# One stage for the constants and the first projection of a four-layer fp32 kernel

### Which function is being tuned?

```python
def L0(x, domain_id, ...):                      # x (B=4, S=1024, D=512), A=128, E=16
    hidden = gelu(x @ down_W.T + down_b)
    idx = clip(domain_id, 0, E - 1)             # one expert per batch
    out = hidden @ expert_W[idx].T + expert_b[idx]
    hidden = where(valid, out, hidden) + domain_emb[idx]
    x = hidden @ up_W.T + up_b + x
    return layernorm(x) * ln_gamma + ln_beta
def L1(x, theta, phi):                          # lanes (0,1) turned by theta, (2,3) by phi, per batch
    ...
def L2(x, mask, timestep, bias, ...):
    emb = silu(sin_emb(timestep)) @ W_ada + b_ada
    scale, shift = split(emb)
    x = layernorm(x) * (1 + scale) + shift
    q, k, v = x @ Wq + bq, x @ Wk + bk, x @ Wv + bv
    ...                                         # attention with bias and mask, then a feed-forward
def L3(x, gate, ...):                           # causal attention, feed-forward, gated residual
    q, k, v = of layernorm(x) * gamma1 + beta1
    ...
```

### Which lines change?

`constants` is gone: its loads and arithmetic are part of `front`. The four experts are fetched from HBM by an index in a register, where all 16 were loaded and summed with one-hot factors. The tables of rotation, scale and shift are made as rows on 4 partitions, written to DRAM, and read back broadcast to 128 partitions, in two parts (batch 0, batches 1 to 3). y has two buffers, and block n-1 is transposed during the up products of block n, ahead of its 12 products. The transposed input xt has one buffer in `front` in place of two. The products go through three PSUM banks and four output places, in `front` and in `project`. Both stages share `projection`, whose wait terms change with it. The loads of `front` are issued in another order.

```diff
             with ExitStack() as memory:
-                self.constants(memory)
                 self.front(memory)
...
+        OUTS = 4
+        out_h = sb("out_h", [P, OUTS, TB], F32)
+        out_l = sb("out_l", [P, OUTS, TB], F32)
...
-        BANKS = (6, 7)
+        BANKS = (5, 6, 7)
...
-            if 2 <= i < 10:
-                pe.wait_ge(taken, 8 * n + i - 1)
+            if 3 <= i < 11:
+                pe.wait_ge(taken, 8 * n + i - 2)
             else:
-                need(pe, values_out, 4 * n + (i - 9 if i >= 10 else i - 1))
-            out = psum[:, BANKS[i % 2], :]
+                need(pe, values_out, 4 * n + (i - 10 if i >= 11 else i - 2))
+            out = psum[:, BANKS[i % 3], :]
...
-        y = sb("y", [P, TT, D])
+        y = sb("y", [P, 2, TT, D])
...
+                # sync engine, prologue
+                for dst, src in ((ids_i, "domain_id"), (steps_i, "timestep")):
+                    sp.dma_start(dst[:, :], ins[src].partition_broadcast(P)).then_inc(indices_in, DMA)
...
+                weights.load(sp, 0)
+                load_transposed(0)
...
+                sp.wait_ge(index_made, 1)
+                for b in range(B):
+                    chosen_row = sp.value_load(index[0:1, b:b + 1], min_val=0, max_val=E - 1)
+                    sp.dma_start(expert_raw[:, b, :], ins["L0_expert_W"][bass.ds(chosen_row, 1), :, :]
+                                 .rearrange("e a o -> a (e o)")).then_inc(experts_in, DMA)
...
+                load_rows(0)
+                weights.load(sp, 1)
+                load_transposed(1)
...
+                sp.dma_start(w_ada[:, :, :], ins["L2_W_ada"].rearrange("(c p) n -> p c n", p=P)).then_inc(ada_in, DMA)
+                sp.wait_ge(rotation_made, 8)
+                sp.wait_ge(beta_made, 4)
+                sp.dma_start(table_rows[:, 0:3 * D], rows[0:B, 0:3, :].rearrange("b k d -> b (k d)")
+                             ).then_inc(rotation_out, DMA)
+                sp.wait_ge(rotation_out, DMA)
+                for i, batches in enumerate((slice(0, 1), slice(1, B))):
+                    sp.dma_start(tables[:, batches, 0:3, :].rearrange("p b k d -> p b (k d)"),
+                                 table_rows[batches, 0:3 * D].partition_broadcast(P)).then_inc(rotation_in[i], DMA)
+                weights.load(sp, 2)
+                weights.load(sp, 3)
+                sp.wait_ge(ada_made, 2)
...
+                # tensor engine, one block
+                def iteration(pe, n, b, half, project):
+                    up_product(n, 0)
+                    up_product(n, 1)
+                    if project:
+                        turn(n - 1, 1 - half)
+                    up_product(n, 2)
+                    up_product(n, 3)
+                    if not project:
+                        ada_product()
+                    if follows(n, 1):
+                        down_product(n + 1)
+                    if project:
+                        project(0)
+                    if follows(n, 1):
+                        expert_product(n + 1, b if half + 1 < BPS else b + 1)
+                    if project:
+                        for k in range(1, 12):
+                            project(k)
...
+                # vector engine, one block
+                    take(0)
+                    take(1)
+                    if project:
+                        split_turned(n - 1)
+                    take(2)
+                    take(3)
+                    variance(0)
+                    if project and follows(n, 1):
+                        split_hidden(n + 1)
+                    low(0)
+                    inverse_deviation(0)
+                    if isinstance(n, int) and n < 2:
+                        dve.wait_ge(rotation_in[n], DMA)
+                    rotate(0, 1)
+                    if first:
+                        weights.low_parts(dve, 2)
+                        take_ada()
+                    elif follows(n, 1):
+                        split_mixed(n + 1, b_next)
+                    rotate(1, 2)
+                    low(3)
...
+                    variance(1)
+                    low(7)
+                    inverse_deviation(1)
...
+                    for t in range(TT):
+                        apply(t)
...
-                            mm = pe.transpose(psum[:, 4 + c % 2, P * t:P * (t + 1)], rows[:, half, t, P * c:P * (c + 1)],
+                            mm = pe.transpose(psum[:, 3 + c % 2, P * t:P * (t + 1)], rows[:, half, t, P * c:P * (c + 1)],
```

More of the change, by code:

```diff
@@ L1283, in projection @@
             w[name] = self.split_tensor(memory, f"w{name}{layer}", [P, DC, D])
-        xt = [(sb(f"xt_h_{i}_", [P, DC, TB], F32R), sb(f"xt_l_{i}_", [P, DC, TB], F32R)) for i in range(2)]
         qk_bias = sb("qk_bias", [P, 2 * DC])
-        out_h = sb("out_h", [P, 2, TB], F32)
-        out_l = sb("out_l", [P, 2, TB], F32)
+        with ExitStack() as stack:
+            early = {name: stack.enter_context(self.nc.sbuf_tensor(f"early_{name}", early[name], F32)) for name in early}
+        xt = [(sb(f"xt_h_{i}_", [P, DC, TB], F32R), sb(f"xt_l_{i}_", [P, DC, TB], F32R)) for i in range(xt_slots)]
+        xt = [xt[i % xt_slots] for i in range(2)]
+        OUTS = 4
+        out_h = sb("out_h", [P, OUTS, TB], F32)
+        out_l = sb("out_l", [P, OUTS, TB], F32)
         out_v = sb("out_v", [P, 2, D], F32)
@@ L1292, in projection @@
         values_out = sem("values_out")
-        qk_stored = [sem(f"qk_stored{i}") for i in range(2)]
+        qk_stored = [sem(f"qk_stored{i}") for i in range(OUTS)]
         v_stored = [sem(f"v_stored{i}") for i in range(2)]
         xt_low = sem("xt_low")
-        BANKS = (6, 7)
+        BANKS = (5, 6, 7)
         qk, v = self.qk[layer], self.v[layer]
@@ L1364, in sp_end @@
         def sp_end(sp):
+            for i in range(OUTS):
+                sp.wait_ge(qk_stored[i], 4 * DMA * 2 * NB)
             for i in range(2):
-                sp.wait_ge(qk_stored[i], 4 * DMA * 4 * NB)
                 sp.wait_ge(v_stored[i], DMA * 2 * NB)
@@ L1378, in front @@
     def front(self, memory):
-        nc, ins, psum, ident = self.nc, self.ins, self.psum, self.ident
+        nc, ins, psum, ident, ident16 = self.nc, self.ins, self.psum, self.ident, self.ident16
         sb = lambda name, shape, dt=F32: memory.enter_context(nc.sbuf_tensor(name, shape, dt))
         sem = self.sem
-        proj = self.projection(memory, 0)
+        tables = sb("tables", [P, B, 5, D])
+        OWN, OTHER, BETA, SCALE, SHIFT = range(5)
+        expert_h, expert_l = sb("expert_h", [P, B, A], F32R), sb("expert_l", [P, B, A], F32R)
+        expert_bias = sb("expert_bias", [P, B])
         down = self.split_tensor(memory, "down", [P, DC, A])
         up = self.split_tensor(memory, "up", [P, D])
-        weights = proj.weights = Weights(self, [
-            [(ins["L0_down_WT"].rearrange("(c p) a -> p c a", p=P), *(part[:, :, :] for part in down), 1.0),
-             (ins["L0_up_WT"], *(part[:, :] for part in up), 1.0)]] + proj.weight_groups("L2_"))
         x_t = sb("x_t", [P, DC, TB])
@@ new lines, in front @@
+        proj = self.projection(memory, 0, 1, {"w_ada": [P, DC, 2 * D], "b_ada": [P, 2 * D], "gamma": [P, D],
+                                              "beta": [P, D], "table_rows": [P, 5, D]})
+        w_ada, b_ada, gamma, beta, rows = (proj.early[name] for name in ("w_ada", "b_ada", "gamma", "beta", "table_rows"))
+        table_rows = nc.dram_tensor("table_rows_out", [B, 5 * D], F32, kind="Internal").ap()
+        weights = proj.weights = Weights(self, [
+            [(ins["L0_down_WT"].rearrange("(c p) a -> p c a", p=P), *(part[:, :, :] for part in down), 1.0),
+             (ins["L0_up_WT"], *(part[:, :] for part in up), 1.0)]] + proj.weight_groups("L2_"))
@@ L1404, in front @@
+        ada_done, ada_made = sem("ada_products"), sem("ada_made")
+        rotation_out, ada_out = sem("rotation_out"), sem("ada_out")
+        rotation_in, ada_tables_in = [sem(f"rotation_in{i}") for i in range(2)], [sem(f"ada_in{i}") for i in range(2)]
+        expert_made, expert_biased = sem("expert_made"), sem("expert_biased")
         x_t_in, rows_in = sem("x_t_in"), sem("x_rows_in")
@@ L1442, in schedule, with load_transposed @@
                 with eng.Fori(1, B - 1) as i:
                     body(eng, i)
-                i, n = B - 1, (B - 1) * BPS
-                front(eng, n + 1, i, 1, lambda k: project(eng, n, i, 0, k))
-                for k in range(12):
-                    project(eng, n + 1, i, 1, k)
+                body(eng, B - 1)
+                final(eng, lambda k: project(eng, NB - 1, B - 1, BPS - 1, k))
             @block.sync
             def _(sp):
+                def load_transposed(n):
+                    need(sp, x_low, n)
+                    sp.dma_start(x_t[:, :, :], ins["x_T"].rearrange("(c p) t -> p c t", p=P)[:, :, bass.ds(n * TB, TB)]
+                                 ).then_inc(x_t_in, DMA)
@@ new lines, in iteration, with final @@
```

(229 more changed lines are left out.)

503 lines of the change are left out of this document (205 added, 298 removed).

### Where does the old version spend its time?

One profiled execution on the slowest core, in us unless ns is written; L12 is line 12 of the kernel. 1 busy time (PEld: TensorE's weight loads), 2 busy tenths in 40 slices (PEclk: granted clock), 3 DMA queues, 4 the chain that ended last, 5 costly groups with the idle time before them and its releaser, 6 DMA issues. The chain is left out here.

```text
span 4488.1 us, 79949 instructions
## 1 busy us (share of the span) xinstructions
PE 4038.0 (90%) x25192; PEld 3023.6 (67%) x25192; DVE 2638.9 (59%) x5402; ACT 2086.5 (46%) x3807; POOL 1726.7 (38%) x1570
## 2 busy tenths in 40 slices
PE   2677889999999997999999798788988969999999
PEld 1565656666666665888888676665555548888887
DVE  6776658888888884333333233287887854333332
ACT  2222258888788883111111122288887842111111
POOL 3122158888888882222222100055555521111111
PEclk6888989999999998999999899899999989999999
DMA  3456599999899983000010177633232330010000
GB/s 129 162 197 212 208 343 340 328 343 332 316 338 329 329 276 130 29 29 29 29 41 26 58 265 263 243 110 120 103 133 95 141 134 31 29 31 29 29 29 19
DMA packets 388257, 713.33 MB, mean 159 GB/s; under 512 B 32292, under 2 KB 184356, under 8 KB 387752
## 3 DMA queue, kind: packets, MB, share of 16 engines
q1 hardware_dynamic: 387880, 708.80, 44.7%
HBM read 515.73 MB, written 192.95 MB: 158 GB/s over the span
## 5 line engine op out<-in xcount | busy, mean ns | idle before, releaser
L772 POOL TENSOR_TENSOR bias<-bias,mask 128x1024 f32<-128x1024 f32 x384 | 813.2, 2153 | 6.9 <-DMA bias<-bias 4.7
L2175 DVE TENSOR_TENSOR ff_act_l<-ff_act_full,ff_act_h 128x512 fp32r<-128x512 f32 x256 | 220.0, 859 | 993.6 <-POOL ff_act_h L2143 993.6
L2110 ACT ACTIVATE ff_act_full<-psum,ff_b 128x512 f32<-128x512 f32 x256 | 176.6, 690 | 1244.2 <-PE psum L92 1244.2
L665 DVE CUSTOM_DVE_ANT_0 shifted<-psum,bias 128x1024 f32<-128x1024 f32 x512 | 620.6, 1212 | 58.8 <-PE psum L597 48.4
L2143 POOL TENSOR_SCALAR ff_act_h<-ff_act_full 128x512 fp32r<-128x512 f32 x256 | 162.8, 636 | 1239.4 <-ACT ff_act_full L2110 1239.3
L719 ACT ACTIVATE weights<-shifted,least 128x1024 f32<-128x1024 f32 x512 | 589.9, 1152 | 90.3 <-DVE least L665 81.7
L607 PE MATMUL psum<-ident,weights 128*128 128x128 f32 x4096 | 557.7, 279 | 8.1 <-issue 4.7
L607 PEld LDWEIGHTS psum<-ident,weights 128*128 128x128 f32 x4096 | 445.6, 141 | 162.5 <-issue 137.1
L1236 POOL TENSOR_SCALAR normal<-weights,inverse 128x896 f32<-128x896 f32 (+7 forms) x512 | 381.9, 749 | 341.1 <-DVE inverse L1157 246.6
L1182 ACT ACTIVATE weights<-shifted,least 128x896 f32<-128x896 f32 (+7 forms) x512 | 397.0, 776 | 96.7 <-DVE least L1138 83.5
L1138 DVE CUSTOM_DVE_ANT_0 shifted<-psum,ahead 128x896 f32<-128x896 f32 (+7 forms) x512 | 381.5, 746 | 72.0 <-PE psum L1057 42.9
(11 more groups left out here) (215 smaller groups left out, 7218.5 us busy)
## 6 DMA issues: line engine op xcount, KB each, us to landing
bias<-bias SPq DMA_DIRECT2D x512, 512.0 KB, 5.8
k_stack<-k_stack_rows SPq DMA_DIRECT2D x128, 512.0 KB, 7.1
q_stack_rows<-out_h SPq DMA_DIRECT2D x128, 256.0 KB, 2.5
q_stack_rows<-out_l SPq DMA_DIRECT2D x128, 256.0 KB, 2.6
k_stack_rows<-out_h SPq DMA_DIRECT2D x128, 256.0 KB, 2.5
k_stack_rows<-out_l SPq DMA_DIRECT2D x128, 256.0 KB, 2.6
q_pair<-q_stack_rows SPq DMA_DIRECT2D x64, 512.0 KB, 6.4
q_stack<-q_stack_rows SPq DMA_DIRECT2D x64, 512.0 KB, 6.9
```

The costliest lines, as they stand in the source:

```text
L665: dve.tensor_tensor_reduce(out=shifted[:, u % 2, :], in0=psum[:, bank:bank + 2, :].rearrange("p b n -> p (b n)"), in1=bias[:, u % RING, :] ...
L772: pool.tensor_tensor(bias[:, u % RING, :], bias[:, u % RING, :], mask[:, tile, :], ALU.add).then_inc(summed, 1)
```

### How long did it take before?

| what | before |
|---|---|
| median of three runs | 4490.02 us |
| profiled execution, time | 4489.92 us |
| profiled execution, span | 4488.1 us |
| mean granted TensorE clock | 0.956 |
| PE busy (share of span) | 4038.0 us (90%) |
| DVE busy | 2638.9 us (59%) |
| ACT busy | 2086.5 us (46%) |
| POOL busy | 1726.7 us (38%) |
| granted clock in 50 to 100, 100 to 150, 250 to 300 us | 0.57, 0.64, 0.94 |

### Faster or slower?

The edit saved 3.2% of the run time.

The changed kernel takes 4341.82 us (median of four runs, 4337.43 to 4345.04) against 4488.31 us for the kernel before: the ratio is 0.9676, with a 95% interval of 0.966 to 0.9693. The profiled execution's span falls from 4488.1 to 4343.3 us, by 144.8 us.

| stretch | before, us | after, us | difference |
|---|---|---|---|
| start to the first transposes of y | 133.9 | 96.1 | -37.8 |
| first to last transposes of y, 7 periods | 417.5 (59.6 each) | 353.8 (50.5 each) | -63.7 |
| last transposes to the first matmul of biased attention | 53.7 | 51.3 | -2.4 |
| biased attention and feed-forward, to the first row load of `project` | 1938.6 | 1938.6 | 0 |
| `project`, to the first score product of causal attention | 364.5 | 341.6 | -22.9 |

A forecast was written before the change was run, and what follows sets the result against it. The prediction took the chain filling the first stage and the period of its 8 blocks as the bounds. Savings of 78 (period), 39 (start) and 3 us (later projection) sum to 120 us, giving 4370 us, range 4335 to 4408.

The forecast's parts named there:

- The start: Front of the first stage: first transposes of y at 95 us instead of 133.90, 39 us saved.
- The period: First stage's blocks of 512 tokens: VectorE sets about 48.5 us instead of about 59.7, saving 78 us over 7 periods.
- VectorE's wait before out_l: First stage: VectorE stands 70.0 us before out_l, on ScalarE and so on PE, each waiting for the other inside one block.
- TensorE's wait for the expert product: First stage's period: PE waits 45.5 us in 6 expert products for low parts that VectorE makes.
- The later projection stage: Later projection: PE's 22.9 us loss to the transposed input's low part hardly changes; 3 us saved in bank and store waits.

### Why was the prediction right in its total and wrong in two of its terms?

The forecast was 4370 us with a range of 4335 to 4408; the kernel took 4341.82 us. The largest part of the gain is the first stage's shorter period: seven periods fell from 417.5 to 353.8 us, 63.7 of the 144.8 us by which the profiled span fell. With y put back into one buffer alone (VectorE then splits the turned block before it takes the next rows) the period rose from 50.5 to 55.1 us, 32.1 us in seven, and the kernel to 4375.34 us; with the third PSUM bank taken away alone it rose to 53.8 us, 22.8 us in seven, and the kernel to 4365.73 us. These two are the main cause. The start gave 37.8 us, `project` 22.9 us, causal attention 17.2 us, all else 3.2 us.

The forecast gain was 120 us: 78 from the period, 39 from the start, 3 from `project`. That the total came out near is partly luck. The period gave 14 us less and `project` 20 us more, which nearly cancel, and the 17 us of causal attention stood in no term.

**The start: right.** The prediction put the first transposes of y at 95 us instead of 133.9; they came at 96.1. It went as described: the down product needs only x, its weights and one split, and starts at 17.72 us instead of 78.45, where the barrier and the sum over 16 experts stood before. From there to the transposes it takes 78.4 us where it took 55.5, so 22.9 us are given back. In this chain three of the four experts are chosen ahead of the first mixed part (28.5 to 36.0 us), VectorE waits 2.4 us for wk, whose load comes late, and 2.6 us for the mixed part of the second block, and it is held by GpSimd (below). The parts of the start were not undone one by one.

**The period: mis-sized by 2 us in each block.** The prediction said that VectorE sets the new period at about 48.5 us, 41 of work and 7 of waits, and counted 78 us. It became 50.5 us and 63.7 us. VectorE's work did not change, 296.8 us in seven periods before and 296.1 after. Its idle time before its groups fell from 119.7 to 57.3 us, or from 17.1 to 8.2 in each, which is nearly the whole gain; 42 of work and 8 of waits are both a little over the forecast. Taking y's second buffer away raises VectorE's wait for the turn from 11.9 to 27.1 us and adds 23.0 us of waits for stores, and the period follows. With two banks its idle time is 80.0 us. So the parts named in the prediction are the ones that count. The turn of block n-1 during block n was not undone by itself.

That VectorE alone sets the period is not shown. TensorE is busy longer than VectorE, 312.1 of the 353.8 us (326.4 of 417.5 before; its mean granted clock rose from 0.89 to 0.94). Followed back from the last transposes of y, from each instruction to what released it in the profile, a period of 50.6 us holds about 24 us of TensorE and 19 us of VectorE: the two still wait for each other.

The prediction also took VectorE's wait before out_l as a wait for ScalarE "and so on PE". Of the 162.8 us that ScalarE stood before out_h in the seven old periods, 82.3 were for TensorE and 80.5 for stores of q and k to land, which the prediction does not name.

**TensorE's wait for the expert product: read as a cost, and only a symptom.** The prediction named first the 45.5 us in which TensorE stood before the expert product. They did vanish, down to 1.6 us. But with the down and expert products put back to their late place the kernel took 4347.29 us, no measurable difference: the wait stays at 1.7 us and TensorE waits for the rows y instead. TensorE waits for VectorE either way, and moving its products earlier only moved the wait.

**The later projection stage: the term that was mis-sized.** The prediction counted 3 us there for bank and store waits; it is 22.9 us. It read TensorE's idle time, which the profile puts down to the low part of the transposed input (22.9 us, and it stays at 23.0) and, with 7.7 us, to out_l. It did not read ScalarE's row, which waited 114.1 us for stores to land before it could reuse an output place. With two places put back the stage took 368.6 us instead of 341.6 and the kernel 4369.09 us; with four places alone in the old kernel the stage fell from 364.5 to 336.3 us and the kernel from 4492.5 to 4442.88 us. The bank is worth nothing there: 341.3 us without it. The sum behind it is short. A product's 12 matmuls start 0.23 us apart, 2.8 us in all, so two places come round in 5.6 us. A place is taken for ScalarE's 0.69 us, VectorE's 0.75 us, four store issues of about 0.57 us and a landing of 2.6 us, by estimate 6.3 us together. Four places give 11 us.

The places gave 28.2 us alone and the change 22.9, since something in it took 5.3 us back. In both projection stages the matmuls of the products start 234 ns apart (median) in the changed kernel and in every run made from it, and 227 ns apart in the two kernels with the old code; in the feed-forward stages it is 227 ns in all of them. By estimate that is 6.6 us for the 1152 matmuls of `project` (233.2 against 227.5 ns in the mean, with four places in both). What in the new code spaces them is open.

**The parts do not add up.** Four places alone are worth 2.2 us a period in the old kernel and nothing in the new one, where 120.3 us of store waits on ScalarE come back with two places and the period stays at 50.2 us. That the third bank and the spare time of ScalarE take them up is argued, not shown: no run had two places and two banks in the new order.

**Causal attention: not foreseen, and open.** Its code is unchanged, and it took 703.3 us instead of 720.5. VectorE's row of the score taking shows part of it; before, and after:

```profile
L1138 DVE CUSTOM_DVE_ANT_0 shifted<-psum,ahead 128x896 f32<-128x896 f32 (+7 forms) x512 | 381.5, 746 | 72.0 <-PE psum L1057 42.9 <-issue 22.2
```

```profile
L917 DVE CUSTOM_DVE_ANT_0 shifted<-psum,ahead 128x896 f32<-128x896 f32 (+7 forms) x512 | 381.9, 746 | 57.9 <-PE psum L836 38.4 <-issue 12.0
```

VectorE stands with no releaser for 22.2 us before and 12.0 us after, in gaps about 90 us apart, 4.2 to 4.6 us long before and 2.1 to 2.4 us after. In the two kernels with the old first stage causal attention took 715.5 and 720.5 us, in the six with the new one 695.7 to 703.3 us, one profile each. Putting VectorE's loop back behind as many VectorE instructions as before did not bring the time back (702.2 us, gaps up to 2.34 us). What else of the program the gaps depend on is not settled. Without this stage the span fell by 127.6 us, against the forecast 120.

### What carries over to other kernels?

Ask how long an output place is taken, from the engine that writes it to the landing of its store, and compare that with the time in which places come round; the profile shows the shortage on the engine that writes the place, not on TensorE. Where two engines wait for each other, take a part away and see whether the period moves: the second buffer of y was worth 32 us here, while an earlier product, whose 45.5 us of waiting looked larger, was worth nothing. A part's worth depends on the others, so measure it both added alone and taken away alone.

### What did the runs show of the hardware?

Some VectorE instructions on SBUF operands are held while a GpSimd instruction runs beside them. In the start of the changed kernel one takes 4.79 us, about as long as GpSimd's subtraction that starts with it, and its like 0.46 us just before:

```profile
37.99 0.46 DVE L1748 SCALAR_TENSOR_TENSOR early_table_rows<-early_beta,sine,early_table_rows 4x128 f32<-4x128 f32 x1
...
38.74 4.79 DVE L1748 SCALAR_TENSOR_TENSOR early_table_rows<-early_beta,minus_sine,early_table_rows 4x128 f32<-4x128 f32 x1
38.74 4.55 POOL L1510 TENSOR_TENSOR x_tl<-x_t,x_th 128x2048 fp32r<-128x2048 f32 x1 [9.08 <-ACT x_th L1427]
```

The Trainium skill, "SBUF — State Buffer", section "Who interferes with whom", says that VectorE and GpSimd share one port pair under an exclusive lock; this trace agrees, with 4.79 us for an instruction of 0.46. In the periods one group of VectorE instructions that GpSimd often runs beside has a mean of 1484 ns, and another of the same shape, beside which it never runs, 748 ns:

```profile
L1608 DVE SCALAR_TENSOR_TENSOR front_scratch<-y,front_moments,tables 128x512 f32<-128x512 f32 x28 | 41.5, 1484 | 0.5 <-DVE front_rstd L1602 0.2
...
L1625 DVE SCALAR_TENSOR_TENSOR front_scratch<-y,front_moments,tables 128x512 f32<-128x512 f32 x28 | 20.9, 748 | 0.5
```

In the first group 11 of the 28 ran beside GpSimd for at least a part of their time and took 2.63 us on average, at most 4.15; the other 17 took about 0.74 us each. Not every form is held: the out_l instruction, which reads PSUM and one SBUF tile, takes 748 ns beside GpSimd and 746 ns without it. By estimate the first group loses about 20 us of VectorE's time in seven periods (28 x 0.736). No run here took GpSimd's work away.

Causal attention, whose code is unchanged, changed its time by 17 us when the code ahead of it changed, for a reason that stays open. A profile of the later stages belongs to every comparison of an early one.
